# State-space stage of a two-layer decoder: step sizes first, one silu phase, ternary weights by signs, exponent by row-tiled products, output in two halves

**Profiler page.** One profiled execution on the slowest core, in us unless ns is written; L12 is line 12 of the kernel. 1 busy time (PEld: TensorE's weight loads), 2 busy tenths in 40 slices (PEclk: granted clock), 3 DMA queues, 4 the chain that ended last, 5 costly groups with the idle time before them and its releaser, 6 DMA issues.

```text
span 195.1 us, 3575 instructions; the slowest of 8 cores (192.3 to 195.1 us)
## 1 busy us (share of the span) xinstructions
PE 151.1 (77%) x1379; PEld 107.4 (55%) x1380; DVE 121.8 (62%) x270; ACT 94.8 (49%) x194; POOL 61.2 (31%) x139
## 2 busy tenths in 40 slices
PE   0007929979259999976999999789999999899420
PEld 0006617554026449942688656388686999378300
DVE  0499999791999916995458851693743227730364
ACT  2794673399998649334302173143338422543101
POOL 3105863986099830198880000000000400000000
PEclk9999995899859999997999999969999999999955
DMA  5999991994970006169996065000000000000000
GB/s 146 255 287 325 198 154 28 261 316 72 119 126 2 0 0 173 46 166 200 239 252 122 0 208 225 0 0 3 3 0 2 3 0 0 2 3 0 0 0 27
DMA packets 5105, 19.33 MB, mean 99 GB/s; under 512 B 704, under 2 KB 1408, under 8 KB 4480
## 3 DMA queue, kind: packets, MB, share of 16 engines
q1 hardware_dynamic: 3360, 14.71, 25.1%
q0 software_dynamic: 1728, 4.39, 15.4%
HBM read 23.36 MB, written 0.13 MB: 120 GB/s over the span
## 4 chain that ended last, share of the span: by engine, by line
PE 58%; DVE 23%; ACT 11%; issue 4%; DMA 3%; SPq 0%; ACTq 0%; DVEq 0%
PE ps L426 14%; PE ps L496 10%; PE ps L461 8%; ACT arena L899 5%; DVE arena L1242 4%; PE ps L843 4%; DMA params<-in_early 3%; DVE arena L1239 3%; PE ps L824 2%; PE ps L682 2%; PE ps L707 2%; PE ps L570 2%; PE ps L813 2%; DVE st L1269 1%; PE ps L781 1%
## 5 line engine op out<-in xcount | busy, mean ns | idle before, releaser
L496 PE MATMUL ps<-arena,dmat 128*32 128x384 bf16 (+2 forms) x324 | 19.6, 378 | 6.1 <-ACT w_lut L902 5.9
L902 ACT ACTIVATE arena<-ps 128x512 f32<-128x512 f32 (+3 forms) x33 | 15.4, 531 | 15.8 <-PE ps L688 6.1
L899 ACT ACTIVATE arena<-arena 128x512 f32<-128x512 f32 (+3 forms) x26 | 16.2, 640 | 10.2 <-DVE arena L1239 6.9
L461 PE MATMUL ps<-arena,cdiag 128*128 128x512 f32 x32 | 16.4, 658 | 1.0 <-ACT wql L902 1.0
L496 PEld LDWEIGHTS ps<-arena,dmat 128*32 128x32 bf16 x324 | 8.3, 103 | 14.8 <-ACT w_lut L902 6.3
L1669 POOL TENSOR_TENSOR arena<-arena 128x512 f32<-128x512 f32 (+1 forms) x3 | 2.8, 934 | 42.5 <-ACT arena L899 42.5
L899 ACT ACTIVATE arena<-rep,consts 128x1840 bf16<-128x1840 bf16 x8 | 14.2, 1819 | 0.0
L1685 POOL DMA_DIRECT2D rep<-in_idx x12 | 7.3, 612 | 19.2 <-DVE U L1242 12.2
L1242 DVE TENSOR_SCALAR arena<-rep,consts 128x1536 bf16<-128x1536 bf16 (+2 forms) x19 | 11.7, 646 | 2.3 <-PE ps L496 2.2
L469 PE MATMUL ps<-wst,ones 128*128 128x1 f32 x4 | 0.9, 292 | 15.2 <-ACT arena L899 15.2
L461 PEld LDWEIGHTS ps<-arena,cdiag 128*128 128x128 f32 x32 | 6.4, 212 | 8.7 <-issue 8.7
(11 more groups left out here) (274 smaller groups left out, 378.4 us busy)
## 6 DMA issues: line engine op xcount, KB each, us to landing
w_o<-in_w_o SPq DMA_DIRECT2D x2, 2048.0 KB, 12.3
arena<-in_w_q SPq DMA_DIRECT2D x1, 2048.0 KB, 21.5
rep<-in_idx POOLq DMA_DIRECT2D x4, 384.0 KB, 21.3
rep<-in_idx POOLq DMA_DIRECT2D x4, 345.0 KB, 10.3
rep<-in_idx POOLq DMA_DIRECT2D x4, 343.0 KB, 9.9
arena<-in_w_in SPq DMA_DIRECT2D x1, 1288.0 KB, 10.5
arena<-in_x SPq DMA_DIRECT2D x2, 512.0 KB, 8.2
U<-in_w_uqT SPq DMA_DIRECT2D x1, 768.0 KB, 13.0
```

Source lines behind the costliest of these rows:

```text
L461: last = mmul(ps[:, k, :].rearrange("p (b t) -> p b t", b=2), cdiag[:, DIAGS.index(c), q, :], xpre[:, c, :, q:q + S], start=(q == 0), stop ...
L496: last = mmul(ps[32 * g:32 * g + 32, bank[("w", c)], 0:w], dmat[:, 1 if signs else 0, m, p, :], plane[:, g, :], start=(m == 0 and p == 0), ...
L899: return nc.scalar.activation(out_, in_, func, **kw_)
L902: return nc.scalar.activation(out_, in_, ACT.Copy)
```

**Timings so far.**

| what | before |
|---|---|
| median of 3 runs | 199.79 us (197.05 to 200.81) |
| profiled execution, its own time | 196.87 us |
| its span on the slowest core | 195.1 us (the cores: 192.3 to 195.1) |
| TensorE busy | 151.1 us, 77% |
| VectorE busy | 121.8 us, 62% |
| ScalarE busy | 94.8 us, 49% |
| GpSimd busy | 61.2 us, 31% |
| chain that ended last | PE 58%, DVE 23%, ACT 11%, issue 4%, DMA 3% |

**Reference program.**

```python
def bitlinear(x, w):      # x: layernorm, 8 bit rounding by row; w: -1, 0 or 1 times its mean absolute value
    return activation_quant(layernorm_noaffine(x)) @ weight_quant(w).T
...
def ssd_scan(x, dt, A, Bm, Cm, D, dt_bias, z):
    dt = jax.nn.softplus(dt + dt_bias)
    dA = jnp.exp(dt * A)
    def step(h, inp):
        xt, dAt, dtt, Bt, Ct = inp
        h = h * dAt[..., None, None] + (dtt[..., None] * xt)[..., None] * Bt[:, :, None, :]
        return (h, jnp.einsum('bhpn,bhn->bhp', h, Ct))
    ...
    y = y + D[None, None, :, None] * x
    return y * jax.nn.silu(z)
...
h = rmsnorm(hidden_states, norm_w)
zxbcdt = bitlinear(h, in_proj_w)                                  # z 512, xBC 768, dt 8 columns
xBC = jax.nn.silu(causal_conv1d(xBC, conv_w, conv_b))             # 4 taps
...
y = rmsnorm(y.reshape(Bb, L, D_INNER), out_norm_w)
return hidden_states + bitlinear(y, out_proj_w)
```

**Patch.** TensorE computes the step sizes (dt, each of 8 heads now repeated four times in the 32 rows of a sequence) before the convolutions. The exponent of M, its row and column parts and the padding are summed by products of 32 rows each, in four row groups, straight into PSUM, so ScalarE takes exponentials from there; before, VectorE subtracted a transposed part. The convolutions of the first half are copied out of PSUM with the bias, and all silus follow after the exponentials. The ternary weights for z and the output projection are made from two Sign activations and one VectorE addition (twice the ternary value; the scales take the 0.5). Four of the eight sign steps of the expansion are multiplied before the output y instead of all eight, and other waiting places take the rest. y is summed by halves. The rotation of the S4D parameters goes to GpSimd, the centring of the second four tiles to ScalarE, and the rotary keys (kr) and w_qr2's load come later.

```diff
-SILU_ORDER = ((4, 3, 0, 1, 2), (4, 1, 2, 3, 0))
+SILU_ORDER = ((4, 2, 3, 0, 1), (4, 3, 1, 2, 0))
 DIAGS = (4, 2, 3)
-CHUNKS = ((4, 3, 2, 0, 1), (4, 0, 1, 2, 3))
+CHUNKS = ((4, 3, 2, 0, 1), (4, 2, 0, 1, 3))
...
+        HOME = (["own", "gate", "U0", "U1", "q0", "down", "own", "gate"] + ["q1", "U0", "U1", "late2", "gate"]
...
-            quantised_in(1)
...
             pe.wait_ge(load["w_uqT"], loaded["w_uqT"])
             for n in range(2):
                 k = claim(("wql", n), (done["wql"], n + 1))
@@ -540,9 +515,28 @@
                         h = m + 8 * e
                         last = mmul(ps[0:QC, k, (m % 4) * P + e * KVC:(m % 4) * P + (e + 1) * KVC], w_uqT[:, h, :], w_ukT[:, h, :], start=True, stop=True)
                 last.then_inc(mm["wql"], 1)
-            conv_channels(1)
+            quantised_in(1)
+            k = claim("own", (done["z_inv"], 1), (done["dt"], 1))
+            for t in range(KT):
+                for b in range(B):
+                    mmul(ps[32 * b:32 * b + 32, k, t * P:(t + 1) * P], qst[:, 4, KT * b + t:KT * b + t + 1].to_broadcast([P, 32]), ident,
+                         start=True, stop=True, tile_position=(0, 32 * b))
+            for b in range(B):
+                last = mmul(ps[32 * b:32 * b + Q, k, S:S + 1], ident[:, P - Q:P], qst[:, 4, KT * b + KT - 1:KT * b + KT], start=True, stop=True,
+                            tile_position=(0, 32 * b))
+            last.then_inc(mm["own"], 1)
+            k = claim("dt", (done["dt"], 2))
+            pe.wait_ge(done["winq"], 2)
+            pe.wait_ge(done["qT"], 2)
+            for b in range(B):
+                last = chunks(ps[32 * b:32 * b + 32, k, 0:S], lambda q: w_dt[:, q, :], lambda q: qT[:, q, b * S:(b + 1) * S], KD)
+            last.then_inc(mm["dt"], 1)
+            k = claim("C", (done["preC"], 1))
+            chunks(ps[:, k, 0:B * HALO].rearrange("p (b t) -> p b t", b=B), lambda q: w_inq[:, q, DI + CC * P:DI + (CC + 1) * P],
+                   lambda q: qT[:, q, 0:NK * P].rearrange("p (b t) -> p b t", b=B)[:, :, S - HALO:S], KD).then_inc(mm["C"], 1)
+            pe.wait_ge(done["cdiag"], 1)
+            convolve(0, 4)
...
-            weights(7)
...
-            pe.wait_ge(done["cum"], 1)
...
+            def decays():
+                for b in range(B):
+                    k = claim(("F", b), (done["exp"], b + 1))
+                    mmul(ps[:, k, (KT - 1) * NH * Q:].rearrange("p (n q) -> p n q", q=Q), identb[:, :],
+                         causalb[:, :].unsqueeze(1).to_broadcast([P, NH, Q]), start=True, stop=False)
+                pe.wait_ge(done["cum"], 2)
                 for t in range(KT):
-                    k = claim(("F", t, a), (done["fall"], KT * a + t + 1))
...
+                    for b in range(B):
+                        r = slice(32 * b, 32 * b + 32)
+                        last = mmul(ps[:, bank[("F", b)], t * NH * Q:(t + 1) * NH * Q], rowt[r, 0, t * P:(t + 1) * P], E[r, :, :].rearrange("p h q -> p (h q)"),
+                                    start=False, stop=(t == KT - 1), tile_position=(32 * b, 0))
+                        if t == KT - 1:
+                            last.then_inc(mm["F"], 1)
+            conv_channels(1)
+            weights(2)
+            decays()
...
+            claim("y", (done["y2"], 1))
+            def states_out(h):
+                bs, k = (2 * h, 2 * h + 1), bank["y"]
+                pe.wait_ge(done["own"], 1)
+                for c in range(KI):
+                    for b in bs:
+                        mmul(ps[32 * b:32 * b + Q, k, c * P:(c + 1) * P], cv[:, c, (b + 1) * S - Q:(b + 1) * S], dD[:, c, :],
+                             start=(c == 0), stop=False, tile_position=(0, 32 * b))
+                pe.wait_ge(done["xtok"], NK // 2 if h == 0 else NK - 1)
+                if h:
+                    pe.wait_ge(done["xtok_last"], 1)
+                pe.wait_ge(done["M"], bs[-1] + 1)
+                for n in range(NH):
+                    for t in range(KT):
+                        for b in bs:
+                            last = mmul(ps[32 * b:32 * b + Q, k, n * HP:(n + 1) * HP], M[:, t, b, n, :], xtok[:, KT * b + t, n * HP:(n + 1) * HP],
+                                        start=False, stop=(n == NH - 1 and t == KT - 1), tile_position=(0, 32 * b))
+                if h:
+                    last.then_inc(mm["y"], 1)
+            states_out(0)
             keys_by_queries(1)
             convolved(1)
-            pe.wait_ge(done["own"], 1)
...
+            states_out(1)
...
+            k = claim("kr", (done["krr"], 1))
+            pe.wait_ge(done["kvc"], 1)
+            mmul(ps[:, k, 0:256], w_kr2[:, 0, :], kvcz[0:KVC, 0, :], start=True, stop=True)
+            mmul(ps[:, k, 256:512], w_kr2[:, 1, :], kvcz[0:KVC, 0, :], start=True, stop=True).then_inc(mm["kr"], 1)
             pe.wait_ge(done["y_q"], 1)
             k = claim("yqT", (done["yqT"], 1))
             for c in range(KI):
                 last = tr(psb(k)[:, c * P:(c + 1) * P], y_q[:, c * P:(c + 1) * P], identb[:, :])
             last.then_inc(mm["yqT"], 1)
+            weights(1)
...
-            weights(2)
+            weights(3)
...
+            for n, i in enumerate(tiles(1)):
+                act.wait_ge(done["x_mean"], n + 5)
+                fn(g[:, i, :], g[:, i, :], ACT.Identity, scale=-1.0, bias=mv[:, i, 0:1]).then_inc(done["x_cent"], 1)
+            rstd(1)
...
+            def sign_pair(above, below, w, j):
+                act.wait_ge(done["wscale"], j + 1)
+                fn(above, w, ACT.Sign, scale=PAST_HALF, bias=wst[:, 8 + j:9 + j])
+                fn(below, w, ACT.Sign, scale=PAST_HALF, bias=wst[:, 6 + j:7 + j]).then_inc(done["w_signs"], 1)
+            sign_pair(le_in[:, :, 0:DI], w_inq[:, :, 0:DI], w_in[:, :, 0:DI], 0)
+            for n in range(2):
+                act.wait_ge(mm["wql"], n + 1)
+                copy(wql[:, 4 * n:4 * n + 4, :].rearrange("p m k -> p (m k)"), ps[0:QC, bank[("wql", n)], :]).then_inc(done["wql"], 1)
             quantised_out(1)
             act.wait_ge(mm["own"], 1)
-            copy(qst[:, 4, OWN:OWN + 1], ps[:, bank["own"], 0:1]).then_inc(done["z_inv"], 1)
+            copy(rowt[:, 1, :], ps[:, bank["own"], 0:S]).then_inc(done["dt"], 1)
+            fn(qst[:, 4, OWN:OWN + 1], ps[:, bank["own"], S:S + 1], ACT.Copy, scale=0.5).then_inc(done["z_inv"], 1)
+            sign_pair(le_out[:, :, :], w_outq[:, :, :], w_out[:, :, :], 1)
+            act.wait_ge(done["consts"], 1)
+            act.wait_ge(done["dt"], 2)
+            link(fn(rowt[:, 2, :], rowt[:, 0, :], ACT.Abs, bias=par("dt_bias")))
+            link(fn(rowt[:, 2, :], rowt[:, 2, :], ACT.Exp, scale=-1.0))
+            fn(rowt[:, 2, :], rowt[:, 2, :], ACT.Ln, bias=eps[:, 2:3]).then_inc(done["sp_ln"], 1)
...
-            convolved(0, SILU_ORDER[0][:1])
-            nc.scalar.preload_act_table_set("natural_log_exp_and_others")
+            evacuated(4)
             signs(2)
-            for n in range(2):
...
+            evacuated(2)
+            act.wait_ge(done["sp_floor"], 1)
+            fn(row[:, 0, :], rowt[:, 2, :], ACT.Ln).then_inc(done["ln_dt"], 1)
             signs(3)
-            act.wait_ge(done["sp_abs"], 2)
-            fn(row[:, 0, :], rowt[:, 2, :], ACT.Ln).then_inc(done["ln_dt"], 1)
+            for b in range(B):
+                act.wait_ge(mm["F"], b + 1)
+                fn(M[:, :, b, :, :].rearrange("p t h q -> p t (h q)"), ps[:, bank[("F", b)], :].rearrange("p (t n) -> p t n", t=KT),
+                   ACT.Exp).then_inc(done["exp"], 1)
             nc.scalar.preload_act_table_set("silu_and_others")
-            weights_out(0)
-            convolved(0, SILU_ORDER[0][1:])
+            convolved(0, SILU_ORDER[0])
             act.wait_ge(done["convC"], 1)
             fn(cvc[:, :, :], cvt[:, :, :], ACT.Silu).then_inc(done["siluC"], 1)
-            nc.scalar.preload_act_table_set("natural_log_exp_and_others")
...
             def tokens_out(i):
                 act.wait_ge(mm["xtok"], i + 1)
@@ -1043,39 +1060,35 @@
                 act.wait_ge(mm["G"], h + 1)
                 copy(G[:, 2 * h:2 * h + 2, :, :].rearrange("p b t q -> p (b t q)"), ps[:, bank[("G", h)], 0:2 * KT * Q]).then_inc(done["G"], 1)
-            signs(1)
...
+            convolved(1, SILU_ORDER[1][:1])
+            weights_out(0)
             by_queries_out(0)
+            act.wait_ge(done["winq"], 1)
+            for i in range(4):
+                tokens_out(i)
+            act.wait_ge(done["s4_rot"], 1)
+            link(fn(s4[:, 7, :], s4[:, 6, :], ACT.Abs))
+            fn(s4[:, 9, :], s4[:, 6, :], ACT.Sin)
+            fn(s4[:, 10, :], s4[:, 7, :], ACT.Sin, scale=-1.0, bias=eps[:, 3:4])
+            signs(2)
+            convolved(1, SILU_ORDER[1][1:])
+            by_queries_out(1)
             act.wait_ge(mm["z"], 1)
             act.wait_ge(done["pool_conv"], sum(map(len, POOL_CONV)))
             act.wait_ge(done["z_inv"], 1)
+            act.wait_ge(done["winq"], 3)
```

(139 more changed lines are left out.)

206 lines of the change are left out of this document (50 added, 156 removed).

**Effect.** New time over old: 0.9457, so faster.

| | before | after |
|---|---|---|
| median of 4 runs | 199.74 us | 188.1 us (187.2 to 188.8) |
| profiled execution, span of the slowest core | 195.1 us | 187.0 us |
| median span of the 8 cores | 193.0 us | 182.75 us |
| VectorE takes y, median of the cores | 81.88 us | 68.20 us |
| TensorE / VectorE / ScalarE / GpSimd busy | 151.1 / 121.8 / 94.8 / 61.2 | 148.8 / 115.5 / 95.3 / 68.2 |

The change is faster: the ratio after to before is 0.9457, 95% interval 0.9346 to 0.9569.

What follows compares the result with a forecast made beforehand. It took ScalarE's queue as the longest up to y, ending near 71 to 73 us, some 10.5 earlier; less 1.3, 0.5 and 1 us given back, net about 8 to 9 from 199.8: 191 us, range 186 to 196.5.

Steps and rivals of the forecast that it cites:

- ScalarE's in-order queue that holds the others: Before y, from 50 to 56 us: signs, table loads and silus on ScalarE leave TensorE only 0.25 us of work.
- the strongest way to the other side: TensorE waits for all five late silus, its clock drops, w_qr2 lands 5 us late: 201 us; chance of slower 0.04.
- the sum of ScalarE's queue: ScalarE's work from 32 us, signs 14.5, silus 7, exponentials 2.5, rest 13, waits 2, puts y's end at 71 to 73 us.
- Three table loads fewer: On ScalarE in the stretch before y: three table loads taken out save about 3.8 us.
- The four expansion steps: On TensorE before y: four of eight expansion steps taken away save 2 to 3 us.
- Filling TensorE's gap before the second half's rows: TensorE's idling at 28 to 38 us, clock 0.66, is filled with table-free products, saving 1 to 2 us.
- VectorE's relief: Before y, VectorE loses the long-armed exponent products' subtraction, two ternary passes and several planes; no separate size given.
- The give-back: Losses set against the gain at y: 1.3 us for moved steps, 0.5 for rotary keys, 1 for w_qr2.
- the two steps that moved there: Two moved expansion steps land in the attention, where TensorE is full, and cost 1.3 us.
- waiting for w_qr2: w_qr2 is issued about six microseconds before its use instead of 23, so 1 us of waiting is likely.
- the later rotary keys: Rotary keys made later on VectorE cost 0.5 us.

**Why the prediction was right, and what in it was wrong.**

The main cause of the gain is where TensorE's work stands. Before, TensorE idled 5.9 us behind ScalarE, was at the lower clock for the 3.6 us after that (0.50), and from the end of the wait on it was nearly full for 27.25 us until y was taken (27.07 us busy, core 4), with work in it that could have been done earlier or later. In the changed kernel the full stretch ahead of y is 15.1 us (core 6). With three of TensorE's places put back together (four expansion steps ahead of y, the convolution of chunk 4 behind the first transposes, the products for wql behind the first convolution) y was taken at 78.65 us instead of 68.20 (81.88 in the kernel before), and the time was 1.1% above that of the kernel before (interval 0.2 to 2.0%).

Point by point:

- The forecast was 191 us, within 186 to 196.5; it is 188.1. That it came this near owes something to luck: y was missed by 3.2 us, and what its own terms give, 10.5 gained at y less 2.8 given back, is 7.7 and not the 8 to 9 that it took off. Direction and mechanism (the stretch before y, ScalarE's in-order queue that holds the others) were right, and the strongest way to the other side, TensorE slowed by waiting for the single silu phase, did not come about: it waited 0.76 us for it on the slowest core, at full clock. The wait and the lower clock do come about, with 6.49 us of waiting, once the convolution of chunk 4 is taken out of that wait; the time is then 195.2 us, with w_qr2 landing in 5.6 to 6.8 us.
- y was to come 10.5 us earlier; it came 13.7 earlier. The step that failed is the sum of ScalarE's queue as the bound up to y's end, 71 to 73 us. That queue bounds only to 53.5 us; from there TensorE does, and it ends at 68.6 (core 6). The queue itself was put too long as well: its eighth sign ended at 68.1 us there, 3 to 5 us before the sum has it. The convolution of chunk 4 was not in the sum: putting it back delays y by 5.05 us, 3.67 of work and the rest clock.
- Three table loads fewer were put at 3.8 us, out of the stretch in which TensorE waits for ScalarE. Four extra ones delayed y by 4.98, or 1.25 each, so three are worth 3.7 where ScalarE is the chain. In the kernel before it was not the chain for two of its four loads: those at 58.05 and 65.50 us stood beside a full TensorE. And with all three still gone, the kernel with TensorE's three places put back was no faster than before.
- The four expansion steps were put at 2 to 3 us; put back, they cost 3.1.
- Filling TensorE's gap before the second half's rows was put at 1 to 2 us; putting the products for wql back behind the first convolution cost 2.9 at y, of which 1.06 is ScalarE's copies. Clock is a part on some cores: instead of 3.5 us the first convolution took 3.99 to 4.44 on four cores and 3.65 to 3.82 on the others.
- VectorE's relief was right in kind: three planes, a pole and a maximum put back ahead of y delay it by 2.7 us. In the kernel before these fillers held VectorE 0.3 to 1.2 us past the last product of y, so 0.9 of the 13.7 us, on average, is theirs.
- The give-back was put at 2.8 us and is 3.4 (13.7 at y, 10.25 at the end). From the first layer norm to the end of the first attention it is 2.0 us: 1.28 for the two steps that moved there, which is all that core 1 shows (31.78 us against 30.5), and on other cores up to 1.37 us of waiting for w_qr2, put at 1. The 0.5 us for the later rotary keys did not show. Instead 1 us is lost ahead of the feed-forward products, which the prediction didn't have. There an expansion step stands in front of the transposes of x_b, and its plane is made after x_b, in the timeline of core 7:

```profile
110.94 0.41 DVE L1256 TENSOR_SCALAR x_b<-xr,lnmv,lnrs 128x256 f32<-128x256 f32 x1 [0.60 <-ACT lnrs L905]
111.39 1.15 DVE L1256 TENSOR_SCALAR arena<-rep,consts 128x1536 bf16<-128x1536 bf16 x2
112.06 0.67 PE L489 MATMUL ps<-arena,dmat 128*32 128x384 bf16 x12 [1.78 <-DVE arena L1256]
112.67 0.44 PE L660 MATMUL ps<-consts,x_b 128*128 128x128 f32 x2
```

x_b is ready at 111.35 and its transposes start at 112.67; in the kernel before they started less than 0.1 us after x_b. Beside it more cores than before are at a lower clock in the feed-forward block, which costs 1.5 us on average from the gate products to the end and for which no run isolates the cause: the 48 gate and up products take 5.50 us on cores 0 and 3 and up to 8.50 on the others, where the kernel before had 5.50 on five cores and 7.16 on three.

What stays open: of the last 3.2 us at y (78.65 against 81.88), 0.9 are VectorE's fillers by the rows; the rest was not divided between the table loads, the short exponent products, the missing subtraction and the ternary signs.

**What to carry to other kernels.**

When one engine's in-order queue holds another, look at what the waiting engine does right after the wait: work that stands there and doesn't depend on it belongs into the wait, or behind the point that matters, and its price is its own time plus the clock of the products that follow an idle stretch. A filler moved out of a full stretch is only free if its new place is not full too and its input is ready there; one step placed ahead of its plane cost 1 us. Before moving a filler, follow which load its end sets off: VectorE's fillers in another place cost 2.7 us at y and 9.5 at the end. By the rows a load of 1.4 MB went ahead of one of 768 KB on which TensorE then waited up to 5.6 us, and it lost about as much again to the lower clock behind the wait; that chain was not isolated by a run.

**What the runs showed of the hardware.**

- After 6.49 us of idling TensorE's clock was at 0.50 for the next 5.2 us, and the same 24 instructions took 5.6 us instead of 3.0. After 0.76 us of idling it stayed at 1.00.
- After 5.43 us of idling, in the kernel with VectorE's fillers ahead of y, it was at 0.50 for 9 us, from 91 to 100 us on core 0, though TensorE was busy all that time.
- After 3.0 to 5.9 us of idling, with the products for wql behind the first convolution, the scale products took 2.02 us on seven cores (1.16 at full speed), and the first convolution 3.65 us on some cores and up to 4.44 on others. In the kernel before the same convolution took 3.80 to 5.33.
- Back-to-back table loads between two sets cost ScalarE 1.28 us each with no further pause, and y moved by 4.98 us for four.
- Landing of the same 768 KB took 5.5 to 6.8 us when issued 0.7 us before a load of 1.4 MB, and 6.1 to 11.9 us, by core, when that load had been issued some 9 us earlier.
